# Graph network kernel: the set-up put in another order, h by graphs copied by ScalarE, the last group's gates in three parts

### What does this kernel compute?

```python
# x: (64, 128, 128) graphs, nodes, features; adj: (64, 128, 128)
h = jnp.maximum(_layernorm(x, axis=-1), 0.0)
xc = jnp.transpose(h, (0, 2, 1))
c = jax.nn.relu(_bn(_conv1d(xc, conv1_w, 0), ...))            # 1 tap
x_conv = jnp.transpose(jax.nn.relu(_bn(_conv1d(c, conv2_w, 8), ...) + xc), (0, 2, 1))   # 17 taps
s = h @ w_se.T + b_se                                         # 3 values a node
sq = jnp.sum(s * s, axis=-1)
dist = sq[:, :, None] + sq[:, None, :] - 2.0 * jnp.einsum('bnd,bmd->bnm', s, s)
A = jnp.exp(-dist) * adj
msg = jax.nn.relu(h @ w_msg.T + b_msg)
x_nmp = jnp.einsum('bnm,bmd->bnd', A, msg)
gi = jnp.concatenate([x_conv, x_nmp], axis=-1) @ w_ih.T + b_ih
gh = h @ w_hh.T + b_hh
r = jax.nn.sigmoid(gi_r + gh_r)
z = jax.nn.sigmoid(gi_z + gh_z)
nn_ = jnp.tanh(gi_n + r * gh_n)
return x + (1.0 - z) * nn_ + z * h
```

### What was edited?

It does four things. (1) The set-up: the convolution's weights come in two transfers, and their sums in four pieces; the first group's layer norm is shared between VectorE and ScalarE, `h` is split straight from PSUM, and the lists of group 0 are written out in another order, with three sub-convolutions ahead of `messages(0)`, the factor transposes behind the sixth, the distance arithmetic of group 0 on VectorE in place of GpSimd, and the second group's transposes and conv1 behind the first half's gates. (2) TensorE multiplies a tile of zeros (`idle`, 128x512) 36 times in the set-up, into a bank that is free then. (3) `hg`, h ordered by graphs, is written by ScalarE from PSUM for every group, and no longer by GpSimd from `hf`; from group 1 on `gates_h` waits for it. (4) In the last group the first half too takes the form of a part, and each part's update is `part_input`, `part_hold`, `part_out`.

```diff
--- before.py
+++ after.py
@@ -68,6 +68,8 @@
...
         ident = sb("ident", [P, P])
+
+        idle = sb("idle", [P, CW], F32R)
...
+
+        LAST = NCH * (NG - 1) + 1
+        PART_BANKS = ((3, 4, 5, 6), (3, 4, 5, 6), (0, 1, 2, 7))
+        PART_COLS = (slice(0, CW), slice(CW, CW + QW), slice(CW + QW, GW))
+
+        def part_of(pair, p):
+            return pair[0][:, :] if p == 0 else pair[1][:, (p - 1) * QW:p * QW]
+
+        def part_bank(p, i):
+            return ps[:, PART_BANKS[p][i], 0:CW if p == 0 else QW]

         def quarter(i):
             return ps[:, i, 0:QW].rearrange("p (l b) -> p l b", b=GB)
...
+        def distances(engine, g):
...
+            s = s_sb[:, :, 0:3]
+            base = 10 * g
+            engine.tensor_copy(six(left, 0), twice(s)).then_inc(s_steps, 1)
+            engine.tensor_tensor(ssq[:], s, s, ALU.mult).then_inc(s_steps, 1)
...
@@ -229,13 +272,16 @@
             sp.dma_start(xin[:, 0:4, :], x_nm[0, :, 0:4, :]).then_inc(xh_landed, 16)
             sp.dma_start(xin[:, 4:8, :], x_nm[0, :, 4:8, :]).then_inc(x_landed, 16)
             sp.dma_start(w_a[:], w_in).then_inc(wa_landed, 16)
-            sp.dma_start(w2[:], w_conv).then_inc(w2_landed, 16)
+            sp.dma_start(w2[:, 0:8, :], w_conv[:, 0:8, :]).then_inc(w2a_landed, 16)
+            sp.dma_start(w2[:, 8:TAPS, :], w_conv[:, 8:TAPS, :]).then_inc(w2b_landed, 16)
             sp.dma_start(wg, w_gate).then_inc(wg_landed, 16)
             sp.dma_start(mask[:], adj_t[0]).then_inc(mask_landed, 16)
             for g in range(NG):
                 if g + 1 < NG:

                     sp.wait_ge(hn_ready, NCH * (g + 1))
+                    if g == 0:
+                        sp.wait_ge(hn_first, 1)
                     sp.dma_start(xin[:], x_nm[g + 1]).then_inc(x_landed, 16)

                 upto(sp, sum_ready, NCH * g)
...
+            for p in range(3):
                 sp.wait_ge(out_ready, LAST + p)
-                sp.dma_start(out[NG - 1, :, part_cols(p)], ob[1][:, local(p)]).then_inc(out_stored[1], 16)
+                sp.dma_start(out[NG - 1, :, PART_COLS[p]], part_of(ob, p)).then_inc(out_stored[min(p, 1)], 16)
             sp.wait_ge(out_stored[0], 16 * NG)
             sp.wait_ge(out_stored[1], 16 * (NG + 1))
...
+            def ln_scale_first():
+                pool.wait_ge(vpe_first, 1)
+                pool.tensor_tensor(rstd[:], vpe[:], neg_half[:], ALU.pow).then_inc(rstd_first, 1)
+
...
             for g in range(NG):
                 if g + 1 < NG:
                     ln_scale(g + 1)
-                    by_graphs(g + 1, 0)
-                    by_graphs(g + 1, 1)
-                    distances(g + 1)
+                    distances(pool, g + 1)

         @block.scalar
         def _(act):
...
+            def ln_rows_first():
+
+                act.wait_ge(rstd_ready, 1)
+                for j in range(4, GB):
+                    last = act.activation(hn[:, j, :], xin[:, j, :], ACT.Identity, bias=nmr[:, j:j + 1],
+                                          scale=rstd[:, j:j + 1])
+                last.then_inc(hn_ready, NCH)
+
+            def h_rows_first():
+                for c, src in ((0, 6), (1, 3)):
+                    act.wait_ge(ht_ps, c + 1)
+                    act.activation(h_hi[0][:, cols(c)], bank(src), ACT.Relu).then_inc(h_hi_first, 1)
+
+            def hf_rows_first():
+                for c, src in ((0, 6), (1, 3)):
+
+                    act.wait_ge(h_lo_ready, c + 1)
+                    act.activation(hf[0][:, cols(c)], bank(src), ACT.Relu).then_inc(hf_ready, 1)
+
+            def by_graphs(g, c, src):
+
+                upto(act, msg_ps, g)
+                act.activation(hg[:, :, c * HALF:(c + 1) * HALF], bank(src).rearrange("p (n b) -> p b n", b=GB),
+                               ACT.Relu).then_inc(hg_ready, 1)
...
@@ -527,13 +568,12 @@
                 act.activation(gn[c][:], gn[c][:], ACT.Tanh, bias=par[:, BIN:BIN + 1]).then_inc(cand_ready, 1)

             lot_high(0)
-            ln_rows(0)
-            h_rows(0, 0, 6)
-            h_rows(0, 1, 3)
             act.wait_ge(row_landed, 32)
             act.wait_ge(row_ready, 2)
             act.activation(row[0:1, :], row_raw[0:1, :], ACT.Copy).then_inc(row_split, 1)
             act.activation(row_hi[32:33, :], row_raw[32:33, :], ACT.Copy).then_inc(row_split, 1)
+            ln_rows_first()
+            h_rows_first()
             lot_high(1)
             lot_high(2)
             act.wait_ge(pool_par, 5)
@@ -541,20 +581,52 @@
             conv1_rows(0, 0, 0)
             conv1_rows(0, 1, 7)
             act.wait_ge(pads_set, 6)
+            v_high_b(0, 0)
+            hf_rows_first()
             lot_high(3)
-            v_high_b(0)
+            v_high_b(0, 1)
             lot_high(4)
-            messages(0)
+            by_graphs(0, 0, 6)
+            by_graphs(0, 1, 3)
             lot_high(5)
-            lot_high(6)
-            v_high_u(0)
-            for n in range(7, len(LOTS)):
+            v_high_u(0, 0)
+            m_shared(0, 0)
+            for n in range(6, 11):
                 lot_high(n)
-            for g in range(NG):
+            v_high_u(0, 1)
+            messages(0, 3)
+            m_shared(0, 1)
+            lot_high(11)
+            factor_rows(0)
+            lot_high(12)
+            exponent(0)
+            m_shared(0, 2)
+            n_high(0, 0, 5)
+            n_high(0, 1, 7)
+            act.wait_ge(pool_par, 8)
+            ghn_rows(0, 0)
+            xc_high(0)
+            ln_rows(1)
+            reset_rows(0, 0)
+            update_rows(0, 0)
+            h_rows(1, 0, 0)
+            h_rows(1, 1, 1)
+            candidate(0, 0)
+            by_graphs(1, 0, 0)
+            by_graphs(1, 1, 1)
+            ghn_rows(0, 1)
+            conv1_rows(1, 0, 2)
+            conv1_rows(1, 1, 7)
+            v_high_b(1, 0)
+            v_high_b(1, 1)
+            messages(1)
+            v_high_u(1, 0)
+            v_high_u(1, 1)
+            reset_rows(0, 1)
+            for g in range(1, NG):
                 ahead = g + 1 < NG
...
                 factor_rows(g)
                 m_shared(g, 0)
                 exponent(g)
@@ -568,31 +640,34 @@
                 n_high(g, 1, 7)
                 if ahead:
                     h_rows(g + 1, 1, 3)
-                if g == 0:
-                    act.wait_ge(pool_par, 8)
+                    by_graphs(g + 1, 0, 6)
...
                 if ahead:
                     conv1_rows(g + 1, 0, 0)
                     conv1_rows(g + 1, 1, 7)
-                    v_high_b(g + 1)
-                reset_rows(g, 0)
-                update_rows(g, 0)
+                    v_high_b(g + 1, 0)
+                    v_high_b(g + 1, 1)
                 if ahead:
+                    reset_rows(g, 0)
+                    update_rows(g, 0)
                     ghn_rows(g, 1)
-                else:
-                    part_ghn(1)
-                    part_ghn(2)
-                candidate(g, 0)
-                if ahead:
+                    candidate(g, 0)
                     messages(g + 1)
-                    v_high_u(g + 1)
-                if ahead:
+                    v_high_u(g + 1, 0)
+                    v_high_u(g + 1, 1)
                     reset_rows(g, 1)
             act.wait_ge(half_set, 1)
+            part_reset(0)
+            part_update(0)
+            part_ghn(1)
+            part_candidate(0)
+            part_ghn(2)
             for p in (1, 2):
-                part_gates(p)
-
+                part_reset(p)
+                part_update(p)
+                part_candidate(p)
         @block.vector
         def _(dve):
...
+            def ln_first():
+                dve.wait_ge(mv_ready, 1)
+                dve.tensor_scalar(vpe[:], mv[:, :, 1], EPS, None, ALU.add).then_inc(vpe_first, 1)
+
+            def hn_rows_first():
+
+                dve.wait_ge(rstd_first, 1)
+                dve.scalar_tensor_tensor(out=nmr[:], in0=mv[:, :, 0], scalar=-1.0, in1=rstd[:], op0=ALU.mult,
+                                         op1=ALU.mult).then_inc(rstd_ready, 1)
+                for j in range(4):
+                    last = dve.tensor_scalar(hn[:, j, :], xin[:, j, :], mv[:, j, 0:1], rstd[:, j:j + 1],
+                                             ALU.subtract, ALU.mult)
+                last.then_inc(hn_first, 1)
+
+            def h_low_first(c, src):
+                dve.wait_ge(h_hi_first, c + 1)
+                dve.scalar_tensor_tensor(out=h_lo[0][:, cols(c)], in0=bank(src), scalar=0.0,
+                                         in1=h_hi[0][:, cols(c)], op0=ALU.max,
+                                         op1=ALU.subtract).then_inc(h_lo_ready, 1)
+
             def level1(g):

                 dve.wait_ge(c_ready, NCH * g + NCH)
...
@@ -793,46 +893,87 @@
                 last = stats_of(0, j)
             last.then_inc(stats_ready, 1)
             moments(0)
+            ln_first()
             lot_low(0)
-            dve.wait_ge(w2_landed, 16)
```

(195 more changed lines are left out.)

219 lines of the change are left out of this document (123 added, 96 removed).

### What did one profiled run look like?

The page is one execution under the profiler, slowest core; times in us unless marked ns, Lnnn a source line. Parts: engine busy times, 40 slices in busy tenths (PEclk is TensorE's granted clock), DMA queues, the critical chain, the costliest instruction groups (busy, mean ns, idle before and its releaser), DMA issues.

```text
span 302.8 us, 5350 instructions
## 1 busy us (share of the span) xinstructions
PE 279.1 (92%) x1907; PEld 254.0 (84%) x1907; DVE 230.5 (76%) x477; ACT 179.4 (59%) x342; POOL 90.5 (30%) x159
## 2 busy tenths in 40 slices
PE   0474999999999999999999999999999999999992
PEld 0254998899988998899988998899988998899892
DVE  4489976796787876796787876796787976776446
ACT  2878466657556566656566566556566576561353
POOL 4845330362205530262205520252305520220000
PEclk9998999999999999999999999999999999999998
DMA  7610030017000530017000440007000420022001
GB/s 246 228 47 1 15 128 2 0 31 246 2 3 0 145 135 1 2 19 259 2 0 2 139 141 0 4 13 247 19 0 2 140 71 0 0 61 82 2 0 69
DMA packets 6654, 18.96 MB, mean 63 GB/s; under 512 B 866, under 2 KB 1252, under 8 KB 6500
## 3 DMA queue, kind: packets, MB, share of 16 engines
q1 hardware_dynamic: 6480, 18.62, 19.0%
q10 hardware_dynamic: 148, 0.01, 0.0%
HBM read 14.43 MB, written 4.19 MB: 62 GB/s over the span
## 4 chain that ended last, share of the span: by engine, by line
PE 88%; POOL 3%; DVE 3%; ACT 2%; DMA 2%; issue 1%; SPq 0%; DVEq 0%; POOLq 0%
PE ps L868 25%; PE ps L870 24%; PE ps L869 24%; PE ps L901 5%; PE ps L933 5%; PE ps L877 2%; PE ps L912 1%; PE ps L898 1%; DMA xin<-x_nm 1%; ACT hn L392 1%; PE ps L923 1%; POOL rstd L285 1%; DMA out<-gate 1%; DVE wt_lo L620 0%; POOL sq L329 0%
## 5 line engine op out<-in xcount | busy, mean ns | idle before, releaser
L868 PE MATMUL ps<-v_hi,wt_hi 128*128 128x256 f32 x320 | 93.4, 292 | 1.4 <-DVE wt_lo L620 1.4
L870 PE MATMUL ps<-v_hi,wt_lo 128*128 128x256 f32 x320 | 90.5, 283 | 0.0
L869 PE MATMUL ps<-v_lo,wt_hi 128*128 128x256 f32 x320 | 90.2, 282 | 0.0
L868 PEld LDWEIGHTS ps<-v_hi,wt_hi 128*128 128x128 f32 x320 | 60.8, 190 | 2.6 <-DVE wt_lo L620 1.5
L869 PEld LDWEIGHTS ps<-v_lo,wt_hi 128*128 128x128 f32 x320 | 60.9, 190 | 0.3
L870 PEld LDWEIGHTS ps<-v_hi,wt_lo 128*128 128x128 f32 x320 | 60.6, 189 | 0.0
L392 ACT ACTIVATE hn<-xin,nmr,rstd 128x128 f32<-128x128 f32 x64 | 25.5, 481 | 20.7 <-POOL nmr L287 20.7
L351 POOL COPY hg<-hf 128x512 f32<-128x512 f32 x16 | 19.5, 1219 | 51.1 <-ACT hf L403 51.1
L326 POOL CAST slots<-s_sb 128x48 fp32r<-128x48 f32 x8 | 1.8, 226 | 94.4 <-ACT s_sb L452 94.4
L868 PE MATMUL ps<-h_hi,wt_hi 128*128 128x512 f32 (+1 forms) x67 | 26.8, 400 | 0.7 <-DVE h_lo L627 0.7
L870 PE MATMUL ps<-h_hi,wt_lo 128*128 128x512 f32 (+1 forms) x67 | 26.3, 392 | 0.0
(11 more groups left out here) (130 smaller groups left out, 636.5 us busy)
## 6 DMA issues: line engine op xcount, KB each, us to landing
mask<-adj_t SPq DMA_DIRECT2D x8, 512.0 KB, 3.5
xt<-x_t SPq DMA_DIRECT2D x8, 512.0 KB, 4.1
out<-gate SPq DMA_DIRECT2D x15, 256.0 KB, 4.1
xin<-x_nm SPq DMA_DIRECT2D x7, 512.0 KB, 3.7
w<-w_conv SPq DMA_DIRECT2D x1, 1088.0 KB, 6.4
gate<-w_gate SPq DMA_DIRECT2D x1, 576.0 KB, 7.4
xin<-x_nm SPq DMA_DIRECT2D x2, 256.0 KB, 2.9
out<-gate SPq DMA_DIRECT2D x2, 128.0 KB, 1.8
```

Of the source, the lines that this page charges most:

```text
L868: pe.matmul(dst, wt_hi[:, blk, :], hi, start=start, stop=False)
L869: pe.matmul(dst, wt_hi[:, blk, :], lo, start=False, stop=False)
L870: return pe.matmul(dst, wt_lo[:, blk, :], hi, start=False, stop=stop)
```

### How long did it take before?

| what | value |
|---|---|
| time, median of 3 | 305.73 us |
| profiled execution: its time, its span | 304.81 us, 302.8 us |
| PE (TensorE matmul) busy | 279.1 us, 92% |
| DVE (VectorE) busy | 230.5 us, 76% |
| ACT (ScalarE) busy | 179.4 us, 59% |
| POOL (GpSimd) busy | 90.5 us, 30% |
| the chain that ended last | PE 88%, POOL 3%, DVE 3%, ACT 2%, DMA 2% |
| `hg<-hf` copy on POOL, 128x512, 16 times | 1219 ns each |
| `h_lo<-hf,h_hi` on DVE, 128x512, 16 times | 1235 ns each |

### What was expected?

TensorE was taken to bound the steady stretch and full VectorE the set-up; set-up 3.5 plus tail 1.4 less 0.5 us for by graphs on ScalarE made 4.4 us gained, so 301.2 us, range 298.4 to 304.4.

### What happened to the run time?

Run time went down by 2.4%.

The changed kernel takes 298.88 us (median of 6, 298.59 to 299.47), the kernel before beside it 306.07 us (median of 6, 305.60 to 308.46): a ratio of 0.976, 95% interval 0.973 to 0.979. The profiled executions are 304.81 us before and 298.59 us after, their spans 302.8 us and 296.8 us; the traces account for these 6.0 us.

What follows compares the result with a forecast made beforehand.

Steps and rivals of the forecast that it cites:

- The time can only come from the set-up and the tail: Steady stretch: TensorE is busy for all of 35.00 us at full clock, and the change removes none of its work there.
- The sub-convolutions start some 6 us earlier, and the distance chain leaves the path: Set-up: sub-convolutions start some 6 us earlier, an estimate; TensorE no longer idles 4.12 us for GpSimd's distance chain.
- VectorE stays the limit, its work ahead of the last weight lot ends at about 42 us, and 4.4 us are gained up to there: Set-up: full VectorE takes on distance arithmetic, ends about 42 us; 2.4 us of group 1 work follows; 4.4 us gained.
- TensorE waits some 2 us for group 1's conv1 rows: End of set-up: group 1's conv1 comes late, so TensorE waits some 2 us for its rows before the messages.
- The clock held by the zeros gives about 1 us back: Set-up: products of zeros hold TensorE's clock, giving about 1 us back.
- The set-up in all: 3.5 us: Set-up: net gain of 3.5 us, after 4.4 us gained, some 2 us of waiting and about 1 us back.
- By graphs on ScalarE costs up to 0.2 us a group, 0.5 us in all: Before each group's gates: two permuted writes of about 0.7 us just fit; at worst 0.2 us over six groups, about 0.5 lost.
- The tail gains 1.4 us: Last group: with the first half's update done earlier, parts 1 and 2 follow TensorE more closely, gaining 1.4 us.

Runs made afterwards that it cites:

- those of the second: The changed kernel, unedited, run again beside the kernel before: 299.32 us against 305.27 us, ratio 0.981 (0.976 to 0.985).

### Why was the prediction right, and where its sizes were off?

The main cause of the gain is the rewritten set-up. In the kernel before, TensorE was held first by VectorE's weight split (first sub-convolution at 21.45 us) and then for 4.12 us by the distance factors, which stood behind GpSimd's chain of 7.1 us. The change lets three sub-convolutions start at 15.06 us without messages or factors, and asks for the factors only behind the sixth, at 28.23 us, just after VectorE has finished them (28.18 us). At the start of the second group's gate matmuls that is 4.74 us (79.46 to 74.72 us), and every later group keeps it. With the products of zeros taken out of the changed kernel, 2.8 of them remain (76.65 us).

The set-up has two parts that no run took apart. Sharing the layer norm's rows between ScalarE and VectorE (they end at 9.81 us in place of 11.94 us) and splitting `h` straight from PSUM let conv1 start 2.33 us earlier. The new order of the lists, with conv1 at full pace, brings the first sub-convolution 3.63 us behind conv1's start in place of 7.69 us. In five traces with the changed order and the distances on VectorE the stretch from the first sub-convolution to the gates' input matmuls took 24.73 to 24.75 us, wherever it began between 15.06 and 17.00 us; so an earlier start is passed on whole, and the 2.33 us of the first part may be up to half of the 4.74 us. That the order alone would have given most of the gain is not shown.

The Trainium skill, in "PSUM — Partial Sum Buffer", section "Engine vs sequencer instructions", says that the queues of ScalarE, VectorE and GpSimd are strict FIFO. The runs agree: with only the distance arithmetic moved to VectorE in the kernel before, TensorE transposed the factors 2.8 us earlier, and then waited 5.7 us for a ScalarE copy whose own input had long been there.

Point by point:

- **The time can only come from the set-up and the tail.** Right. From the second group's gates to the last group's it is 204.20 us before and 204.20 us after.
- **The sub-convolutions start some 6 us earlier, and the distance chain leaves the path.** Right: 6.39 us, and the factor transposes wait for nothing. It took both the place and the engine. With the arithmetic left on GpSimd in the new order, TensorE waited 2.25 us and about 2.1 us were lost in the trace; with it put on VectorE in the old order, 2.1 to 3.5 us were lost.
- **VectorE stays the limit, its work ahead of the last weight lot ends at about 42 us, and 4.4 us are gained up to there.** The limit is right: the input matmuls waited 1.17 us for that lot, and without zeros the stretch from the first sub-convolution to the input matmuls took 24.74 us against 24.75 us with them, though TensorE ran its first part at half pace. The size is off: that lot ended at 39.67 us, so the gain there was 6.6 us after the 2.4 us of work still to come. This estimate, 2.3 us late, is the largest error of the sum.
- **TensorE waits some 2 us for group 1's conv1 rows.** It waited 1.13 us.
- **The clock held by the zeros gives about 1 us back.** Taking the zeros out cost 1.9 us at the second group's gates, of which 0.3 us is a later landing of weights: 1.6 us or more. But these are not a term beside the others, as the forecast had them: they lie in the earlier start of the first sub-convolution, and so in the 6.6 us above. Put alone into the kernel before, the zeros gave 0.55 us in the trace and 1.2 us by the medians (304.62 us against 305.87 us): VectorE's statistics stood at 30.41 us either way, and the chain ran over them.
- **The set-up in all: 3.5 us.** It gave 4.7 us. The terms forecast, 4.4 - 2 + 1, make 3.4 us. By the traces it is 8.99 us at the gates' input matmuls, less 2.4 us of work still to come, 1.13 us of wait, 0.27 us up to group 1's first sub-convolution and 0.45 us at its factor transposes, which the forecast did not have: 4.74 us.
- **By graphs on ScalarE costs up to 0.2 us a group, 0.5 us in all.** It cost nothing. Each copy takes 0.62 us, both end at 74.19 us and the gates start at 74.72 us. What it freed was off the path: VectorE's `h_lo` next to it fell from a median of 1.13 us to 0.68 us, and no group got shorter. The Trainium skill, in "SBUF — State Buffer", section "SBUF: two separate sides", says that the pair of ports shared by VectorE and GpSimd is an exclusive lock: between a VectorE operation with two SBUF inputs and a GpSimd operation that reads SBUF, whichever starts first has the pair for its whole length and the other is blocked. The trace agrees: GpSimd's copy ran from 78.01 to 79.22 us, and the `h_lo` that began at 78.64 us took 1.13 us and ended at 79.77 us, 0.55 us behind the copy; the fast one has no copy beside it.
- **The tail gains 1.4 us.** 0.31 us on TensorE and 0.95 us behind its last matmul, 1.26 us; with the old tail put back, 1.3 us of it came back (5.91 us behind the last matmul in place of 4.93).

The sum forecast was 4.4 us. The traces give 6.0 us, more mainly by VectorE's earlier end (2.2 us), the shorter wait (0.9 us) and the copy that cost nothing (0.5 us), less the 1 us of the clock that was counted by itself and the 0.7 us lost on the way; the tail and the rounding took 0.1 us each. The medians of the first comparison give 7.2 us, and those of the second 6.0 us. The time of 298.88 us so lies near the fast end of the forecast range (298.4 to 304.4 us). The difference of these two is spread between executions. One source of it is seen: the convolution's weights land 5.0 to 6.6 us after the issue of their first piece, and the changed kernel's first sub-convolution moved with that from 15.06 to 16.45 us. Whether that is all of it stays open.

### What carries over to other kernels?

In a set-up where every engine works a list in order, a wait belongs to whichever list has the needed item too far down. Before work is moved to a quicker engine, follow the result through the next list as well. The same arithmetic on VectorE was needed in one order and cost 2 us or more in the other. Products of zeros that keep TensorE at its fast level pay most where TensorE's own matmuls are on the path: 1.6 us or more in the trace of the new set-up, 0.55 us in that of the old.

### What did the runs show of the hardware?

TensorE's slow level did not show in the granted clock at the start of these executions. Conv1's matmuls of the kernel before, with a granted clock of 1.00 over that stretch:

```profile
14.33 0.63 PE L869 MATMUL ps<-h_lo,wt_hi 128*128 128x512 f32 x1
14.75 0.63 PE L870 MATMUL ps<-h_hi,wt_lo 128*128 128x512 f32 x1
```

and the same in the changed kernel, behind the zeros:

```profile
11.74 0.39 PE L1018 MATMUL ps<-h_lo,wt_hi 128*128 128x512 f32 x1
11.97 0.39 PE L1019 MATMUL ps<-h_hi,wt_lo 128*128 128x512 f32 x1
```

They follow each other in 0.42 us and in 0.23 us. 512 columns in 0.42 us are the 1.2 GHz level, in 0.23 us the 2.4 GHz one. Later in the kernel before, after 4.12 us of idle, the granted clock does show it:

```profile
27.50:30.60 3.10, 3.03 (x14) 3.03 (x15) 3.10 (x6) 3.10 (x7) 0.02 (x1) 0.50 0.01 3
```

The Trainium skill, in "TensorE: Matmul & The Clock Gate", section "Wait — 56ns, not 53.3ns?", gives 426.7 ns from start to start for 512 columns while the array is cold; the 0.42 to 0.43 us here agree.

Eleven small operations of the distance arithmetic, each waiting for the one before in part, took 7.1 us on GpSimd (20.44 to 27.52 us in the kernel before), and 1.8 us on VectorE (26.35 to 28.18 us in the changed one).
